# A transformer block in fp32 on one core: the output bias added in the attention phase, the ternary weights made in smaller parts at other places, buffers rearranged

## The edit

The bias `out_b` is added by GpSimd to `x_sb` in attention, before the store, and no longer to `x_in` in the MLP phase; the stores to `x_dram` are issued one step later, ahead of the block transfers, and wait for the bias. The first ternary matrix is made in eight parts, one in each of attention steps 6 to 10 and 12 to 14; the second in four parts in the first MLP sample. The threshold of the first matrix is computed in step 5, that of the second in step 11. `below` becomes two buffers of a quarter of its size, and `ek`, `k1`, `kf` lie elsewhere in SBUF.

```diff
--- before.py
+++ after.py
@@ -109,9 +109,13 @@
             w2_raw = sb(ph, "w2_raw", [P, M, D])
 
             w_scaled = sb(ph, "w_scaled", [P, C * F])
-            below = sb(ph, "below", [P, C * F])
+            below1 = sb(ph, "below1", [P, C * F // 4])
             f1_raw = sb(ph, "f1_raw", [P, C, F])
+            ek = sb(ph, "ek", [P, T, D])
+            k1 = sb(ph, "k1", [P, T, D])
+            kf = sb(ph, "kf", [P, T, D])
             f2_raw = sb(ph, "f2_raw", [P, M, D])
+            below2 = sb(ph, "below2", [P, C * F // 4])
             rows_kv = sb(ph, "rows_kv", [P, 2 * D])
             row_v = sb(ph, "row_v", [P, D])
...
@@ -131,9 +135,6 @@
             xhat = sb(ph, "xhat", [P, T, D])
             gap(ph, "gap_xT", 256)
             xT = [sb(ph, f"xT_{k}", [P, C, N], F32R) for k in "hl"]
-            k1 = sb(ph, "k1", [P, T, D])
-            ek = sb(ph, "ek", [P, T, D])
-            kf = sb(ph, "kf", [P, T, D])
             v_sb = sb(ph, "v_sb", [P, T, C, VW])
             eq = sb(ph, "eq", [P, C, N])
...
@@ -327,6 +329,8 @@
                     else:
                         sp.wait_ge(x_done, 2 * (i + 3 - RING))
                     sp.dma_start(src_sb[:, slot], rows_of(src_rows, i + 2)).then_inc(s_src[slot], 16)
+                if i >= 2:
+                    store_x(i - 2)
                 if turns:
                     sp.wait_ge(blocks0_done, i + 2 - DIRECT)
                     sp.dma_start(xhat_blocks, src_blocks).then_inc(s_blocks0, 16)
@@ -334,9 +338,10 @@
                     for j in range(P // Q):
                         sp.dma_start(*turned_quadrant(src_turned, xhat_blocks, j)).then_inc(s_turned0, 16)
 
-                if exists(i, 1):
-                    sp.wait_ge(x_done, 2 * i)
-                    sp.dma_start(rows_of(x_dram, i - 1), x_sb[:]).then_inc(s_stored, 16)
+            def store_x(i):
+
+                sp.wait_ge(xb_done, i + 1)
+                sp.dma_start(rows_of(x_dram, i), x_sb[:]).then_inc(s_stored, 16)
 
             attention_step(0)
             sp.dma_start(f1_raw[:], fw1.rearrange("(c p) n -> p c n", p=P)).then_inc(s_f1, 16)
@@ -347,7 +352,7 @@
             for i in range(1, S - 2):
                 attention_step(i)
 
-            sp.wait_ge(s_stored, 16 * (S - 3))
+            sp.wait_ge(s_stored, 16 * (S - 4))
             sp.wait_ge(w_lo, 2)
             sp.dma_start(x_in[:], rows_of(x_dram, 0)).then_inc(s_x, 16)
...
@@ -390,7 +395,8 @@
                     load_residual(i + 2)
 
             load_x(1)
-            attention_step(S)
+            store_x(S - 2)
+            store_x(S - 1)
             load_residual(1)
             sp.wait_ge(s_stored, 16 * S)
...
@@ -414,11 +420,11 @@
             pool.memset(eps4[:], LN_EPS).then_inc(setup_act, 1)
             pool.wait_ge(setup_act, 6)
 
-            def add_bias(j):
-
-
-                pool.wait_ge(s_x, 16 * (j + 1))
-                nc.gpsimd.tensor_tensor(x_in[:], x_in[:],
+            def add_bias(i):
+
+
+                pool.wait_ge(x_done, 2 * (i + 1))
+                nc.gpsimd.tensor_tensor(x_sb[:], x_sb[:],
                                         row_out[:].rearrange("p (o d) -> p o d", o=1).broadcast_to([P, T, D]),
                                         ALU.add).then_inc(xb_done, 1)
...
@@ -448,6 +454,10 @@
                 if i >= DIRECT - 1:
                     src_moments(i + 2)
                 scale(pool, LN_SRC, i + 2)
+                if i >= 1:
+                    if i == 1:
+                        pool.wait_ge(s_rows_out, 16)
+                    add_bias(i - 1)
 
             scale(pool, LN_SRC, 0)
             scale(pool, LN_SRC, 1)
@@ -457,16 +467,15 @@
                     low_part(w_scaled[:], [w[:].rearrange("p a b -> p (a b)") for w in w1s], 0)
                 if i == 3:
                     low_part(w2_raw[:], [w2_hl[:, :, 0:D], w2_hl[:, :, D:2 * D]], 1)
-            pool.wait_ge(s_rows_out, 16)
-            add_bias(0)
             scale(pool, LN_X, 0)
+            add_bias(S - 3)
 
             def mlp_step(i, back, front, ahead):
                 if front:
 
                     pool.wait_ge(s_res, 16 * (i + 2))
-                    pool.wait_ge(xb_done, i + 2)
+                    pool.wait_ge(s_x, 16 * (i + 2))
                     nc.gpsimd.tensor_tensor(r_sb[:], r_sb[:], x_in[:], ALU.add).then_inc(r_done, 1)
                     pool.wait_ge(r_done, 2 * (i + 1) + 1)
                     pool.wait_ge(x1_done, T * (i + 2))
@@ -477,9 +486,12 @@
                     scale(pool, LN_Z, i - 1)
                 if back and front:
                     add_ffn_bias(i)
+                elif not back:
+                    add_bias(S - 2)
                 if ahead:
-                    add_bias(i + 2)
                     scale(pool, LN_X, i + 2)
+                if not back:
+                    add_bias(S - 1)
                 if ahead:
                     scale(pool, LN_R, i + 1)
...
@@ -903,17 +915,18 @@
                 divide(i, 0)
                 denominators(i, 1)
 
-            def ternary(k):
-
-
-                n, quarter = k // 4, k % 4
-                raw, q = ((f1_raw, fq1), (f2_raw, fq2))[n]
-                part = slice(quarter * C * F // 4, (quarter + 1) * C * F // 4)
-                raw, q = (x[:].rearrange("p a b -> p (a b)")[:, part] for x in (raw, q))
-                nc.vector.tensor_scalar(below[:, part], raw, thr_neg[:, n:n + 1], None,
+            def ternary(n, k, parts):
+
+
+                size = C * F // parts
+                raw, q, below = ((f1_raw, fq1, below1), (f2_raw, fq2, below2))[n]
+                raw, q = (x[:].rearrange("p a b -> p (a b)")[:, k * size:(k + 1) * size] for x in (raw, q))
+                if n or k:
+                    dve.wait_ge(tern_done, F1_PARTS * n + k)
+                nc.vector.tensor_scalar(below[:, 0:size], raw, thr_neg[:, n:n + 1], None,
                                         ALU.is_lt).then_inc(below_done, 1)
-                dve.wait_ge(below_done, k + 1)
-                nc.vector.scalar_tensor_tensor(out=q, in0=raw, scalar=thr[:, n:n + 1], in1=below[:, part],
+                dve.wait_ge(below_done, F1_PARTS * n + k + 1)
+                nc.vector.scalar_tensor_tensor(out=q, in0=raw, scalar=thr[:, n:n + 1], in1=below[:, 0:size],
                                                op0=ALU.is_gt, op1=ALU.subtract).then_inc(tern_done, 1)
 
...
-            def abs_total():
-                dve.wait_ge(abs_done, 16)
-                nc.vector.tensor_reduce(abs_tot[:], abs_sum[:], AX.X, ALU.add).then_inc(thr_done, 1)
-
...
@@ -1002,11 +1016,15 @@
 
             attention_step(0, more_biases, v_bias)
             attention_step(1, lambda: scale_w1(0), lambda: scale_w1(1), shift_b1)
-            for i in range(2, LAST):
+            for i in range(2, FIRST):
                 attention_step(i)
-            attention_step(LAST, None, abs_total, thresholds)
-            for n in range(4):
-                attention_step(LAST + 1 + n, lambda: ternary(2 * n), lambda: ternary(2 * n + 1))
+            attention_step(FIRST, None, lambda: abs_total(0), lambda: thresholds(0, FIRST))
+            for i in range(FIRST + 1, LAST):
+                attention_step(i, None, lambda: ternary(0, i - FIRST - 1, F1_PARTS))
+            attention_step(LAST, None, lambda: abs_total(1), lambda: thresholds(1, LAST))
+            for i in range(LAST + 1, S - 1):
+                attention_step(i, None, lambda: ternary(0, i - FIRST - 2, F1_PARTS))
+            attention_step(S - 1)
 
...
@@ -1069,6 +1087,8 @@
                         dve.wait_ge(r2_done, T * j + 2)
                         stats(LN_R, j, r2, (0, 1))
                         if not exists(j, 1):
+                            ternary(1, 1, F2_PARTS)
+                            ternary(1, 2, F2_PARTS)
                             split(1, x1h_done, x1l_done, x1T)
                     if t >= 2:
...
@@ -1110,6 +1130,8 @@
                     early = HEAD - 2 if exists(i, 1) else HEAD - 1
                     for m in range(early):
                         gelu_low(i + 1, m)
+                        if m == 2 and not exists(i, 1):
+                            ternary(1, 3, F2_PARTS)
                     if exists(i, 1):
                         split_x2(i)
...
@@ -1196,6 +1218,7 @@
             residual(S - 1)
             x_stats(1)
             mlp_tile(0, 0)
+            ternary(1, 0, F2_PARTS)
             mlp_output(0, True)
             mlp_step(0, True, True)
...
@@ -1329,10 +1353,12 @@
             attention_step(2, before_state=lambda: pe.wait_ge(b1c_done, 1))
             for i in range(3, FIRST):
                 attention_step(i)
-            for i in range(FIRST, LAST):
+            attention_step(FIRST, before_state=lambda: abs_over_partitions(0))
+            attention_step(FIRST + 1, before_state=lambda: pe.wait_ge(thr_done, 2))
+            for i in range(FIRST + 2, LAST):
                 attention_step(i)
```

(44 more changed lines are left out.)

## The program it belongs to

```python
D, F, HEADS = 256, 1024, 16                 # src is (16, 512, 256) float32
def attn_block(src):
    a = linear_attention(layer_norm(src, g1, be1), qkv_w, qkv_b) @ out_w + out_b
    x = src + a                             # out_b is the bias that the change moves
    h = gelu(layer_norm(x, g2, be2) @ w1 + b1)
    return x + h @ w2 + b2
def quantize(W):                            # ternary: -1, 0, 1
    gamma = mean(abs(W))
    return clip(round(W / (gamma + 1e-5)), -1, 1)
def ffn(x):
    return relu(x @ quantize(W1).T + fb1) @ quantize(W2).T + fb2
x = layernorm(src + attn_block(src))
return layernorm(x + ffn(x))
```

## The kernel as it stood

| | before |
|---|---|
| time, median of 3 (lowest to highest) | 891.11 us (890.59 to 893.16) |
| profiled execution, its own time | 894.22 us |
| its span | 892.4 us |
| TensorE busy | 863.7 us, 97% |
| VectorE busy | 745.1 us, 83% |
| ScalarE busy | 527.7 us, 59% |
| GpSimd busy | 282.6 us, 32% |
| chain that ended last | TensorE 87%, VectorE 6%, issue 3%, ScalarE 2% |
| granted TensorE clock | 1.00 throughout |

### One profiled run, no edit

How to read it: one execution, slowest core, us unless ns; L and a number is a source line. 1 busy time by engine, 2 the same in 40 slices (tenths; PEclk the granted TensorE clock), 3 DMA queues, 4 the chain that set the end, 5 groups by cost and what they waited for, 6 DMA issues and landing times.

```text
span 892.4 us, 15380 instructions
## 1 busy us (share of the span) xinstructions
PE 863.7 (97%) x5030; PEld 755.2 (85%) x5030; DVE 745.1 (83%) x1761; ACT 527.7 (59%) x933; POOL 282.6 (32%) x280
## 2 busy tenths in 40 slices
PE   6999999999989999999999999999999999999997
PEld 4898989898878888978789897887978889787896
DVE  6889989899997588887988879788887878879776
ACT  4667656575556647474565746657474574845634
POOL 1033212111131426334152442525334162342421
PEclk9999999999999999999999999999999999999999
DMA  9143343443411122314222241322314223151201
GB/s 329 38 139 129 124 153 119 142 143 114 156 61 57 63 69 73 119 48 164 71 94 94 71 144 68 117 94 71 118 52 160 75 90 118 47 165 66 76 25 48
DMA packets 45684, 91.46 MB, mean 102 GB/s; under 512 B 4944, under 2 KB 29392, under 8 KB 45648
## 3 DMA queue, kind: packets, MB, share of 16 engines
q1 hardware_dynamic: 45232, 90.20, 29.7%
q10 hardware_dynamic: 416, 0.80, 0.3%
HBM read 52.71 MB, written 38.27 MB: 102 GB/s over the span
## 4 chain that ended last, share of the span: by engine, by line
PE 87%; DVE 6%; issue 3%; ACT 2%; DMA 1%; POOL 0%; DVEq 0%; POOLq 0%; ACTq 0%
PE pH L1222 30%; PE pO L1364 13%; PE pH L1383 13%; PE pO L1403 13%; PE pO L1369 7%; PE pO L1261 3%; PE pO L1222 3%; PE pT L1212 2%; PE pT L1286 2%; PE pH L1286 1%; DVE x2T_l L1049 1%; DMA qkv_raw<-qkv_w_dram 1%; DVE hT_l L1014 1%; ACT pH L652 1%; ACT hT_h L657 1%
## 5 line engine op out<-in xcount | busy, mean ns | idle before, releaser
L298 POOL TENSOR_TENSOR rstd<-veps,half 128x4 f32<-128x4 f32 x62 | 75.1, 1212 | 356.7 <-DVE veps L291 354.9
L1364 PE MATMUL pO<-w_hl,hT_h 128*128 128x512 f32 x512 | 131.2, 393 | 0.0
L1014 DVE TENSOR_TENSOR hT_l<-pH,hT_h 128x512 fp32r<-128x512 f32 x128 | 85.5, 687 | 48.2 <-ACT hT_h L657 48.1
L652 ACT ACTIVATE pH<-pH,b1c 128x512 f32<-128x512 f32 x128 | 84.7, 662 | 53.0 <-PE pH L1222 46.1
L702 ACT ACTIVATE u_sb<-pH,cols 128x512 f32<-128x512 f32 x128 | 87.7, 690 | 38.3 <-PE pH L1383 37.1
L1364 PEld LDWEIGHTS pO<-w_hl,hT_h 128*128 128x128 f32 x512 | 92.1, 189 | 16.6
L1136 DVE TENSOR_TENSOR uT_l<-u_sb,uT_h 128x512 fp32r<-128x512 f32 x128 | 88.7, 693 | 5.8 <-ACT uT_h L706 1.3
L1383 PE MATMUL pH<-x2T_h,fq 128*128 128x512 f32 x256 | 80.9, 399 | 10.8 <-DVE hT_l L1014 10.8
L669 ACT ACTIVATE x1T_h<-x 128x512 fp32r<-128x512 f32 x28 | 16.1, 624 | 108.5 <-DMA x<-x_blocks 108.5
L1383 PE MATMUL pH<-x2T_l,fq 128*128 128x512 f32 x256 | 80.0, 395 | 0.0
L657 ACT ACTIVATE hT_h<-pH 128x512 fp32r<-128x512 f32 x128 | 77.0, 601 | 4.0
(11 more groups left out here) (167 smaller groups left out, 1890.0 us busy)
## 6 DMA issues: line engine op xcount, KB each, us to landing
x_blocks<-blocks SPq DMA_DIRECT2D x28, 512.0 KB, 2.7
src_sb<-src_dram SPq DMA_DIRECT2D x16, 512.0 KB, 4.1
x_dram<-x_sb SPq DMA_DIRECT2D x16, 512.0 KB, 2.9
x_in<-x_dram SPq DMA_DIRECT2D x16, 512.0 KB, 3.7
r_sb<-src_dram SPq DMA_DIRECT2D x16, 512.0 KB, 3.3
out_dram<-o_sb SPq DMA_DIRECT2D x15, 512.0 KB, 3.4
x<-x_blocks SPq DMA_DIRECT2D x56, 128.0 KB, 2.9
x_turned<-x_blocks SPq DMA_DIRECT2D x56, 128.0 KB, 2.9
```

Source lines behind the costliest of these rows:

```text
L298: nc.gpsimd.tensor_tensor(rstd[n][:], veps[n][:], half4[:], ALU.pow).then_inc(scale_done[n], 1)
L652: nc.scalar.activation(pH[:, m % 4], pH[:, m % 4], ACT.Gelu, bias=b1c[:, m:m + 1]).then_inc(g_done, 1)
L1014: nc.vector.tensor_tensor(hT[1][:, m], pH[:, m % 4], hT[0][:, m].bitcast(F32), ALU.subtract).then_inc(hl_done, 1)
L1364: return nc.tensor.matmul(pO[:, t % 2], hT[0][:, m, t * P:(t + 1) * P], w2_hl[:, m], start=m == 0, stop=m == M - 1)
```

## Timing with the edit

Run time went down by 1.5%.

| | before | after |
|---|---|---|
| time, median of 4 (lowest to highest) | 892.13 us (890.59 to 893.16) | 878.72 us (878.47 to 879.64) |
| ratio, 95% interval | | 0.9853 (0.9833 to 0.9873) |
| profiled execution, its span | 894.22 us, 892.4 us | 878.47 us, 876.6 us |

The account below looks back on a forecast made before the run. TensorE, busy 97% of the span, was taken as the bound, its work unchanged. 891.1 - 12.8 (MLP waits) - 4.5 (attention) + 2 (new costs) = 875.8, predicted as 876 us, range 870 to 884.

Parts of the forecast that it names:

- The ways in which time was to be won: TensorE's waits in the MLP steps, 12.8 us, and time in which its attention work waits or stretches, 4.5 us.
- a collision of two engines in the MLP steps: MLP steps: GpSimd's bias addition delays VectorE's x2T_l, so TensorE waits eight times for hT_l; removing it saves 12.8 us.
- the gain as forecast: Attention steps from 197.81 to 265.88 us: smaller ternary parts and a later GpSimd addition give 4.5 us back.
- New costs: First MLP sample: four ternary quarters of 1.2 us; before each store: GpSimd's bias; 2 us charged in all.
- The collision of one ternary part with the r_sb additions: First MLP sample: one of four ternary quarters of 1.2 us runs beside GpSimd's r_sb additions, within the 2 us charged.
- The feared delay of the block transfers by the store ahead of them: All 13 steps: earlier store delays turned xhat, about 1.5 us each; with half the stalls back 901.7 us; slower 0.04.

## Afterwards

### Why the prediction was nearly right, and the step that missed

The prediction was 876 us, a gain of 15.1 us from a median of 891.1; measured were 878.72 us, a gain of 13.4 us from 892.13, inside the range of 870 to 884. The ways in which time was to be won were right; the number came out 2.7 us low, mainly by the starting point from which the gains were subtracted.

**The main cause: a collision of two engines in the MLP steps, as forecast.** In each MLP step VectorE makes the low parts of two matrices in split fp32 by subtraction, a pair of x2T_l and then hT_l, for which TensorE waits. GpSimd's bias addition on x_in (2.64 us) started as soon as the load of x_in landed. In steps where it began before VectorE's second x2T_l subtraction, that one stood still until it ended: the pair took 3.49 instead of 1.29 us, hT_l was late, and TensorE waited 1.3 to 1.4 us, eight times in the profiled execution. With the addition moved to attention, 13 steps take 482.04 instead of 494.80 us: 12.8 us, the size of the forecast term, and the step before them another 0.4 us less. With the bias moved alone the kernel took 882.8 us (894.6 before, same chip), with the ternary and buffer part alone 892.4 us. A spare addition whose result nobody uses, at the old place, brought the waits back: 890.19 us in the median, and ten waits of 14.2 us in all in its profiled execution of 895.5 us. The same addition held back until both x2T_l subtractions were done, about a microsecond later, cost nothing (878.58 us). So it is the overlap, not the dependency and not GpSimd's load.

The Trainium skill, page "SBUF — State Buffer", section "Who interferes with whom", says that a VectorE instruction with two SBUF inputs contends with a GpSimd instruction that reads SBUF. It calls the port pair that they share an exclusive lock, and says that the order of issue decides who is blocked. The traces agree: x2T_l (both inputs in SBUF) is held, while two hT_l subtractions (one input in PSUM) take their usual 1.28 us beside an addition.

**Attention: the gain as forecast.** Two ternary quarters per step before the k features made four steps 68.07 us long; with an eighth in each of the first three and none in the last they take 63.38 us, 4.7 us less against 4.5 forecast. With the ternary and buffer part alone they took 64.60 us, with the bias moved alone 67.71 us: 3.5 us are the ternary change's own, 0.4 us the bias's, and the last 0.9 us came only with both. In each of these two kernels the trace shows a ternary operation held in these steps. With the ternary part alone, GpSimd's addition on x_in held a ternary operation for 2.51 us (usually 0.48); with the bias alone, an r_sb addition held one of the larger parts for 2.75 us (usually 0.75). That these account for the 0.9 us was not tested.

**New costs: near the size charged, but partly for reasons not seen.** 2 us were charged; the profiles show 1.1 us in attention steps 4 and 5 and 0.6 us between attention and the first ternary half. The collision of one ternary part with the r_sb additions was named and came (2.77 us for an operation that took 0.75 before). Not seen was that the bias addition moved into attention would push GpSimd's other work: the 4.63 us low part of w2 slid from 77.49 to 82.27 us and held the k features (VectorE's operation on `ek` and `k` that TensorE needs next) for 2.1 us. Halving that operation freed them (0.67 us) and took 0.6 us off the step; the step after it is still 0.4 us too long, of which 0.12 us are the sum over partitions for the first threshold and the rest stays open. Nor was it seen that GpSimd's r_sb addition would hold a k feature in the last attention step (2.50 us). That is inside the 63.38 us and is still to be won: the two steps that end there take 32.04 us instead of 31.2. The feared delay of the block transfers by the store ahead of them did not come: from 105.43 to 199.28 us the steps take 15.6 us each, as before.

**The step that missed: what the gain was subtracted from.** The forecast read 12.8 us of waits from a profiled execution of 894.22 us and took them from the median of 891.11 us. From the execution that was read, the same sum gives 894.2 - 15.3 = 878.9 us, against 878.72 measured (878.47 in the profiled execution, whose span is 15.8 us shorter). A collision hangs on when a DMA lands, so their number can change from one execution to the next. That the median of 891.11 us had about two collisions fewer (3.1 us at 1.6 us each) is an estimate, not seen in a trace: one execution of each kernel was profiled. The scatter fits: the kernel before ran from 890.59 to 893.16 us here, at 894.6 us in the median on the chip of four of the experiments and at 898.02 us on the chip of the one with the halved low part, while the kernels without the early addition that keep the rest of the change (as changed, with the late spare addition, with the halved low part) had medians from 878.26 to 878.72 us.

### What to carry to other kernels

When a VectorE operation that reads SBUF is now and then longer by up to the length of a GpSimd operation, look at what GpSimd runs at that moment. Starting that work a microsecond later, beside operations that read PSUM, gave all of the time back here without making it shorter. Before work is added to a GpSimd stage, follow what it pushes behind it. And take a gain read from one profiled execution off that execution's own time, above all where the stall depends on when a DMA lands.

### What the runs showed of the hardware that was not expected

How sharp the collision is. These are the pair and the addition in a step of the kernel before that lost nothing:

```profile
346.85 1.29 DVE L1049 TENSOR_TENSOR x2T_l<-x_turned,x2T_h 128x512 fp32r<-128x512 f32 x2
347.50 2.90 POOL L421 TENSOR_TENSOR x_in<-x_in,row_out 128x1024 f32<-128x1024 f32 x1 [1.55 <-DMA x_in<-x_dram]
```

The addition began 0.65 us behind the start of the pair, so the second subtraction was already running and GpSimd's own operation was stretched, to 2.90 us. At 0.30 us behind (383.93 and 384.23) VectorE lost 2.2 us instead. In the MLP steps of the three profiled kernels that had such an addition early, VectorE was held wherever the addition started 0.30 to 0.54 us behind the pair, and never where it started 0.61 us or more behind: a tenth of a microsecond in a DMA's landing decides over 1.6 us of the kernel. Between these bounds the exact start does not matter. In the steps of the kernel before that were held, the addition always ended 2.94 to 2.95 us behind the start of the pair, which was always 3.49 us long; where it met the pair and lost nothing, it ended 3.55 to 3.57 us behind. The recorded start is thus not where the work begins: it fits an addition that gets in between the two subtractions or after both.

VectorE's scalar_tensor_tensor with both tensors in SBUF is held as well: the k features took 1.95, 2.50 and 2.77 us beside GpSimd's work, 0.67 us otherwise. The ternary comparison, which reads a single large tensor, was held too (2.30 us at 244.69 us of the kernel before, 0.45 us at 242.27), so counting two large inputs does not find every victim. Its stream transposes and batch-norm statistics ran at their usual time beside GpSimd's additions (1.31 us for the pair of transposes at 337.54 us of the kernel before, with an addition from 336.52 to 338.92; 0.75 us for two statistics at 339.50, as at 335.89, with an addition from 339.09 to 341.49).
